# ScalarE seeds the accumulators of the state sums and of the down projection; one-pass transposes, 128-row broadcasts and new orders

## The edit

- D times u: the matrix `skip` and its matmuls go. ScalarE writes D times u into the sum's half of the bank ahead of each half of the channels (`seed_skip`), and the sums add onto it.
- x1: ScalarE copies it into the down projection's half of the bank (`seed_x1`) ahead of the first chunk. The result is then a plain copy out by ScalarE (`copy_result`); VectorE's addition goes.
- The two turns of normed activations carry `is_transpose=True`.
- `comb_parts`, `combT` and the selection matrix `csel` have 128 rows instead of 40.
- The shared banks are dealt anew, and the orders of all engines within a step are new. The first sequence goes through its convolution and projections ahead of the steps; the statistics of x are taken one step earlier; the exponentials of the router open ScalarE's step; the logarithm and the reciprocal root of the norms stand ahead of the decays of group 5.

```diff
-GATE_BANK = [0, 2, 1, 0, 0, 0, 0]
-UP_BANK = [1, 0, 2, 1, 1, 2, 1]
-
-EARLY = 4
-COMB_BANK = [0, 1, 0, 1, 0, 1]
+GATE_BANK = [0, 2, 2, 1, 0, 1, 2]
+UP_BANK = [1, 0, 0, 2, 2, 0, 2]
+
+COMB_BANK = [1, 1, 0, 1, 2, 0]
...
-        csel_rows = read[:].rearrange("p b j t -> p (b j t)")[0:LOW + EXPERTS, 0:ROUTED]
+        csel_rows = read[:].rearrange("p b j t -> p (b j t)")[:, 0:ROUTED]
...
-        skip = sb("skip", [P, HALVES, P])
...
-        csel = sb("csel", [LOW + EXPERTS, ROUTED], F32R)
+        csel = sb("csel", [P, ROUTED], F32R)
...
-        comb_parts = sb("comb_parts", [P, TILES, LOW + EXPERTS], F32R)
-        combT = sb("combT", [LOW + EXPERTS, T], F32R)
+        comb_parts = sb("comb_parts", [P, TILES, P], F32R)
+        combT = sb("combT", [P, T], F32R)
...
-        combT_ps = banks[1][0:LOW + EXPERTS, 0:T]
+        combT_ps = banks[2][:, 0:T]
         gate_ps = banks[2]
-        xnT_ps = banks[2][:, 0:T]
+        xnT_ps = banks[1][:, 0:T]
         conv_ps = banks[2]
-        g_ps = banks[2][0:GATES, 0:T]
-        z_ps = banks[2][:].rearrange("p (c t) -> p c t", c=HALVES)
-        xn2T_ps = banks[2][:, 0:T]
-
-
-        logit_ps = banks[2][:, 0:16].rearrange("p (j e) -> p j e", j=TILES)
-        marked_ps = banks[1][:, 0:TILES * (FILL + EXPERTS)].rearrange("p (j e) -> p j e", j=TILES)
-        inv_ps = banks[1][:, 36:38]
-        comb_ps = banks[1][:, 48:64].rearrange("p (j e) -> p j e", j=TILES)
+        g_ps = banks[0][0:GATES, 0:T]
+        z_ps = banks[0][:].rearrange("p (c t) -> p c t", c=HALVES)
+        xn2T_ps = banks[1][:, 0:T]
...
+            def seed_skip(n, half):
+                act.wait_ge(u_done, n + 1)
+                act.wait_ge(y_taken, HALVES * n + half)
+                act.activation(y_ps, u[n % RU][:, half, :], ACT.Identity,
+                               scale=skip_d[:, half:half + 1]).then_inc(y_seeded, 1)
+
+            def seed_x1(n):
+                act.wait_ge(x1_done, n + 1)
+                act.wait_ge(result_done, n)
+                if n == 0:
+                    act.wait_ge(sum_done, 18)
+                    act.wait_ge(y_taken, 4)
+                act.copy(down_ps, x1[n % 2][:].rearrange("p j d -> p (j d)")).then_inc(down_seeded, 1)
+
+            def copy_result(n):
+                act.wait_ge(down_mm, CHUNKS * (n + 1))
+                act.wait_ge(stored[n % 2], 16 * (n // 2))
+                act.copy(result[n % 2][:].rearrange("p j d -> p (j d)"), down_ps).then_inc(result_done, 1)
...
```

ScalarE, the new order of one step and of the start:

```diff
+            def body(k, on, later):
+                if on(-2):
+                    router_exps(k - 2)
+                if on(-2) or on(1):
                     act.preload_act_table_set("silu_and_others")
                 if on(-2):
+                    silu(k - 2, 0)
+                    silu(k - 2, 1)
+                if later(2):
+                    norm1(k + 2)
+                if on(-2):
+                    silu(k - 2, 2)
+                if on(0):
+                    seed_skip(k, 0)
+                if on(-2):
+                    silu(k - 2, 3)
+                if on(1):
+                    gate_silu(k + 1)
+                if on(0):
+                    act.preload_act_table_set("natural_log_exp_and_others")
+                    decays(k, 2)
+                if later(2):
+                    xn_high(k + 2)
+                if on(-2):
+                    copy_combT(k - 2)
+                if on(0):
+                    decays(k, 3)
+                if later(2):
+                    xn_low(k + 2)
+                if on(0):
+                    decays(k, 4)
+                if later(1):
+                    act.preload_act_table_set("softplus")
                 if on(2):
+                    act.wait_ge(xnT_low, k + 3)
+                if on(-2) and not on(2):
+                    act.wait_ge(silu_done, PAIRS * (k - 2) + 4)
+                if later(1):
+                    softplus(k + 1)
+                if on(-3):
+                    copy_result(k - 3)
+                if later(1):
+                    copy_delta(k + 1)
+                if on(-2):
+                    seed_x1(k - 2)
+                if k == -1:
+                    act.wait_ge(weights_ready, WEIGHTS)
                     act.preload_act_table_set("natural_log_exp_and_others")
                     decays(0, 0)
                     decays(0, 1)
                     act.preload_act_table_set("silu_and_others")
+                if later(2) or on(-2):
+                    act.preload_act_table_set("silu_and_others")
+                if later(2):
+                    conv_silu(k + 2)
+                if on(-2):
+                    silu(k - 2, 4)
+                    silu(k - 2, 5)
+                if on(0):
+                    seed_skip(k, 1)
+                if later(2):
+                    copy_g(k + 2)
+                if on(-2):
+                    silu(k - 2, 6)
+                if later(3) or on(-1) or on(0) or later(1):
                     act.preload_act_table_set("natural_log_exp_and_others")
+                if later(3) or on(-1):
+                    log_vars(k - 1)
+                    rstds(k - 1)
                 if on(0):
                     decays(k, 5)
                     decays(k, 6)
                 if on(-1):
+                    norm2(k - 1)
                 if on(0):
                     decays(k, 7)
                 if on(-1):
+                    xn2_high(k - 1)
+                if later(2):
+                    copy_z(k + 2)
+                if on(-1):
+                    xn2_low(k - 1)
+                if later(1):
                     decays(k + 1, 0)
                     decays(k + 1, 1)
 
...
+            log_vars(-4)
+            rstds(-4)
+            act.preload_act_table_set("silu_and_others")
+            norm1(0)
+            xn_high(0)
+            xn_low(0)
+            copy_weights()
+            act.preload_act_table_set("silu_and_others")
+            act.wait_ge(weights_ready, EARLY_WEIGHTS)
+            conv_silu(0)
+            copy_g(0)
+            act.preload_act_table_set("softplus")
+            act.wait_ge(z_mm, 1)
+            act.activation(delta_ps, z_ps, ACT.Softplus).then_inc(delta_done, 1)
+            act.wait_ge(delta_done, 1)
+            act.copy(dd[:, :, 0, :], delta_ps).then_inc(dd_done, 1)
+            act.preload_act_table_set("natural_log_exp_and_others")
+            steps(body)
...
```

VectorE, then TensorE:

```diff
-                    dve.tensor_tensor(result[n % 2][:].rearrange("p j d -> p (j d)"), down_ps,
-                                      x1[n % 2][:].rearrange("p j d -> p (j d)"), ALU.add).then_inc(result_done, 1)
...
-            for half in range(HALVES):
-                dve.tensor_scalar(skip[:, half, :], ident[:], skip_d[:, half:half + 1], None,
-                                  ALU.mult).then_inc(weights_ready, 1)
...
-                    if g == 0:
-                        pe.matmul(y_ps, skip[:, half, :], u[n % RU][:, half, :], start=True, stop=False,
-                                  skip_group_check=True)
...
-                    fresh = chunk == 0 and not on(0)
-                    for j in range(TILES):
-                        last = pe.matmul(down_ps[:, j * DIM:(j + 1) * DIM], features[0:r, chunk, j * P:(j + 1) * P],
-                                         ffn_down[0:r, chunk, :], start=fresh and j == 0, stop=(chunk == CHUNKS - 1),
-                                         skip_group_check=True)
...
+            def turn_xn(n):
+                pe.wait_ge(ln1_done, n + 1)
+                for j in range(TILES):
+                    last = pe.matmul(xnT_ps[:, j * P:(j + 1) * P], xn[:, j, :], ident[:], start=(j == 0), stop=False,
+                                     is_transpose=True, skip_group_check=True)
+                last.then_inc(xnT_mm, 1)
...
+            def turn_xn2(n):
+                pe.wait_ge(ln2_done, n + 1)
+                for j in range(TILES):
+                    last = pe.matmul(xn2T_ps[:, j * P:(j + 1) * P], xn2[:, j, :], ident[:], start=(j == 0), stop=False,
+                                     is_transpose=True, skip_group_check=True)
+                last.then_inc(xn2T_mm, 1)
...
+            def down(n, chunk):
+                r = rows(chunk)
+                if chunk in (0, 2):
+                    pe.wait_ge(h_done, PAIRS * n + chunk // 2 + 1)
+                elif chunk == NSH or chunk % 2 == 0:
+                    pe.wait_ge(hc_done, COMBS * n + (chunk - NSH + 1) // 2 + 1)
+                for j in range(TILES):
+                    last = pe.matmul(down_ps[:, j * DIM:(j + 1) * DIM], features[0:r, chunk, j * P:(j + 1) * P],
+                                     ffn_down[0:r, chunk, :], start=False, stop=(chunk == CHUNKS - 1),
+                                     skip_group_check=True)
+                last.then_inc(down_mm, 1)
...
```

TensorE, the new order of one step:

```diff
+            def body(k, on, later):
+                if on(-3):
+                    pe.wait_ge(hc_done, COMBS * (k - 3) + 6)
+                if on(-2):
```

(209 more changed lines are left out.)

1061 lines of the change are left out of this document (422 added, 639 removed).

## The computation

```
x1 = x + attn(layernorm(x))
out = x1 + ffn(layernorm(x1))

attn: u, o = split(x @ W_in.T)              # 256 + 256
      u = silu(causal_conv4(u) + conv_b)
      delta_lo, b, c = split(u @ W_gate.T)  # 64, 16, 16
      delta = softplus(delta_lo @ W_delta.T + delta_bias)
      h = exp(A * delta) * h + (delta * u) * b     # 256 channels x 16 states, over time
      y = sum_s(h * c) + D * u
      return (y * sigmoid(o) * o) @ W_out.T
ffn:  scores = softmax(x @ gate_w.T); the best 2 of 8, normed, times 2.5, give combine
      y = sum_e combine[e] * ((silu(x @ w_gate[e]) * (x @ w_up[e])) @ w_down[e])   # width 176
      return y + (silu(x @ sw_gate) * (x @ sw_up)) @ sw_down                       # width 352
```

## Baseline

| | |
|---|---|
| time, median of 3 runs | 1220.03 us (1216.91 to 1220.68) |
| span of the profiled execution | 1213.8 us |
| PE busy | 1121.7 us (92%) |
| PE weight loads busy | 918.1 us (76%) |
| DVE busy | 1069.3 us (88%) |
| ACT busy | 1003.7 us (83%) |
| POOL busy | 1068.8 us (88%) |
| DMA, 16 engines, share of the busiest queue | 37.0% |

### One profiled run, no edit

The page is one execution under the profiler, slowest core; times in us unless marked ns, Lnnn a source line. Parts: engine busy times, 40 slices in busy tenths (PEclk is TensorE's granted clock), DMA queues, the critical chain, the costliest instruction groups (busy, mean ns, idle before and its releaser), DMA issues. The chain is left out here.

```text
span 1213.8 us, 25690 instructions
## 1 busy us (share of the span) xinstructions
PE 1121.7 (92%) x9075; PEld 918.1 (76%) x9075; DVE 1069.3 (88%) x1702; ACT 1003.7 (83%) x2115; POOL 1068.8 (88%) x502
## 2 busy tenths in 40 slices
PE   5667999999999999999999999999999999998887
PEld 4445887787878778788887877778777778876676
DVE  5568999999998999999999999999999999998854
ACT  5878888988887898888889888888888888887642
POOL 3899999999998999999999999999999999998820
PEclk8768999999999999999999999999999999998899
DMA  7433444343334434324443433344343334433000
GB/s 195 121 96 81 111 110 110 85 115 85 83 104 108 106 89 115 87 79 107 112 111 80 115 93 78 103 111 111 80 115 102 80 92 110 107 94 91 5 6 9
DMA packets 71481, 115.05 MB, mean 95 GB/s; under 512 B 8173, under 2 KB 30394, under 8 KB 71354
## 3 DMA queue, kind: packets, MB, share of 16 engines
q1 hardware_dynamic: 71354, 113.42, 37.0%
HBM read 41.04 MB, written 5.24 MB: 38 GB/s over the span
## 5 line engine op out<-in xcount | busy, mean ns | idle before, releaser
L423 POOL TENSOR_TENSOR inject<-rep,bc 128x1024 f32<-128x1024 f32 x256 | 605.7, 2392 | 26.3 <-DMA rep<-dd 26.3
L433 POOL TENSOR_TENSOR read<-state,bc 128x1024 f32<-128x1024 f32 x192 | 453.4, 2384 | 11.7 <-DVE state L702 10.2
L702 DVE TENSOR_TENSOR_SCAN state<-decay_ps,inject 128x1024 f32<-128x1024 f32 x192 | 431.6, 2276 | 20.1 <-ACT decay_ps L526 19.3
L526 ACT ACTIVATE decay_ps<-rep,neg_a 128x255 f32<-128x255 f32 x1024 | 425.4, 461 | 8.2 <-DVE state L702 3.4
L1004 PE MATMUL acc_ps<-ffn_down,features 128*128 128x128 f32 (+1 forms) x1792 | 244.8, 281 | 0.5 <-DVE features L731 0.5
L1004 PEld LDWEIGHTS acc_ps<-ffn_down,features 128*128 128x128 f32 (+1 forms) x1792 | 220.3, 192 | 23.2 <-issue 6.6
L970 PE MATMUL work_ps<-xn2T_part,ffn_gate 128*128 128x256 f32 x1344 | 218.4, 299 | 5.8 <-ACT g_silu L513 3.0
L513 ACT ACTIVATE g_silu<-work_ps 128x512 f32<-128x512 f32 x224 | 134.6, 601 | 104.5 <-PE work_ps L970 93.3
L970 PEld LDWEIGHTS work_ps<-xn2T_part,ffn_gate 128*128 128x128 f32 x1344 | 179.4, 192 | 51.3 <-ACT g_silu L513 21.8
L979 PE MATMUL work_ps<-xn2T_part,ffn_up 128*128 128x256 f32 x1344 | 192.5, 283 | 0.0
L723 DVE TENSOR_TENSOR features<-g_silu,work_ps 128x512 f32<-128x512 f32 x224 | 150.0, 681 | 46.0 <-PE work_ps L979 45.4
(11 more groups left out here) (134 smaller groups left out, 1244.5 us busy)
## 6 DMA issues: line engine op xcount, KB each, us to landing
rep<-dd SPq DMA_DIRECT2D x256, 256.0 KB, 4.7
bc<-bc_rows SPq DMA_DIRECT2D x64, 512.0 KB, 4.8
x_in<-in_L_attn_x_dram SPq DMA_DIRECT2D x32, 128.0 KB, 2.1
out_dram<-result SPq DMA_DIRECT2D x32, 128.0 KB, 1.8
bc_rows<-g_sb SPq DMA_DIRECT2D x32, 32.0 KB
state<-in_L_ffn_w_gate_dram SPq DMA_DIRECT2D x1, 704.0 KB, 4.5
inject<-in_L_ffn_w_up_dram SPq DMA_DIRECT2D x1, 704.0 KB, 6.0
ffn_down<-in_L_ffn_w_down_dram SPq DMA_DIRECT2D x1, 704.0 KB, 7.2
```

The source lines that it names most:

```text
L423: pool.tensor_tensor(inject[:, at % RI], du_all, b_all, ALU.mult).then_inc(inject_done, 1)
L433: pool.tensor_tensor(read[:, at % RR], state[:, at % RS], c_all, ALU.mult).then_inc(read_done, 1)
L526: last = act.activation(decay_ps[:, at % 2, j, 1:T], rep[(HALVES * n + half) % RP][:, j, 0, 1:T], ACT.Exp, scale=neg_a[:, col:col + 1])
L702: dve.tensor_tensor_scan(to, decays, inject[:, at % RI].rearrange("p j t -> p (j t)"), 0.0, ALU.mult, ALU.add).then_inc(state_done, 1)
```

## Measured

The edit saved 3.5% of the run time.

| | before | after |
|---|---|---|
| time, median | 1218.47 us (4 runs, 1215.77 to 1220.68) | 1176.32 us (4 runs, 1174.62 to 1179.1) |
| ratio to before | | 0.9653, 95% interval 0.9623 to 0.9682 |
| span of the profiled execution | 1213.8 us | 1172.9 us |

What follows compares the result with a forecast made beforehand. The prediction took the kernel to be paced by engines other than GpSimd, TensorE's nearly full in-order queue first. 1.13 us less a sequence over about 31 periods gives 34 us; 1220 less 34 is 1186 us, 1166 to 1210 in 8 of 10.

Steps and rivals of the forecast that it cites:

- its 34 us for TensorE's work: Mid-run: skip matmuls (0.6 us) and half the norm turns (0.53) leave TensorE; 1.13 us a sequence over about 31 periods.
- the sum: Mid-run period falls from 35.3 to 34.2 us by TensorE's 1.13 us; VectorE's dropped addition is left out.
- GpSimd's wait for rstd: Mid-run, 1.27 us a sequence: log and rstd move ahead of four exponentials; wait shrinks as far as ScalarE waits less for TensorE.
- ScalarE can carry four more passes: Mid-run: four 128x256 passes at 0.36 us each add 1.45 us a sequence to ScalarE; fits, but only just.
- GpSimd's floor of 33.2 us: Mid-run: GpSimd's work is 0.94 of the 35.3 us period; the predicted 34.2 us stays above it.
- The 128-row broadcasts count as nothing: Broadcasts with 128 rows were counted as adding no time.
- The start and the drain stay as they are: Both ends of the run: start and 54 us drain, in which GpSimd has nothing left, were left unchanged.
- The rival: Mid-run: ScalarE's in-order queue sets the pace; late seeds and bank reuse cost 1.5 us against 1.1 won; slower had chance 0.11.

Runs made afterwards that it cites:

- its four variants: Kernel after with: TensorE's old work given back, 1198.41 us; turns alone given back, 1185.26; one VectorE product back behind scan 5, 1190.72; root behind group 5, 1177.35.

## Review

### Why the prediction was right on the whole and wrong in its mechanism

The forecast was faster, 1186 us; measured were 1176 us against 1218. The main cause of the result is that the period of a sequence is set by a loop from engine to engine, which the change shortened from 35.02 to 33.82 us; over 31 sequences that is 37 of the 42 us. It did so in two ways. With all of TensorE's old work put back into the new orders the kernel still took 1198.4 us, 20 us under the kernel before: so much is due to the orders, together with the new deal of the banks and the addition that VectorE lost, which were not tried apart. The other 22 us come from the work taken off TensorE, of which 0.71 of 1.13 us a sequence count in the new orders; of this work, the transposes alone were worth nothing in the old order and 9 us in the new one, and the skip products were not tried in the old order.

That the forecast lay within 10 us is in part luck: its 34 us for TensorE's work were 22, and the 20 us of the orders, for which it had nothing, more than made up for it.

- **TensorE, nearly full and in order, sets the pace, and the period follows its 1.13 us less work almost whole, 34 us.** This step failed. In the old order the one-pass transposes of the normed activations alone moved nothing (1221.4 us, ratio 1.0029 with 0.9994 to 1.0063), and in the new order the 1.13 us given back cost 22 us, 0.71 us a sequence. That TensorE was busy for 386 of 400 us told that it had little room, not that each of its instructions counted: in the old order the transpose of xn was followed by a wait for VectorE's routing (10.3 us over 17 sequences), which simply grew to 15.1. The size of the work was right for the weight loads, which are 35.5 us shorter over 32 sequences, 1.11 each.
- **What the sum had nothing for: the orders.** The loop runs from VectorE's scans of groups 5 to 7 over TensorE's gate and up products to ScalarE's silu of pair 3 of the experts, and over ScalarE's queue back to the decays of group 5 and its scan. The three stretches took 7.83, 7.67 and 19.52 us and take 6.65, 6.94 and 20.23. VectorE's two products of features and combine weights went from between the scans to ahead of them, where it has to wait for the decays anyway; with one of them put back the kernel took 1190.7 us, 14 us more, with no work added. TensorE's stretch lost the up products of pair 2 and a down product, which moved behind the silu of pair 3; that this makes the 0.73 us is read from the order of its rows and was not tried alone.
- **GpSimd's wait for rstd, the reciprocal root of the norms (1.27 us a sequence), shrinks.** It went to zero, and was worth next to nothing. With the root moved back behind the decays of group 5 in the new order the kernel took 1177.4 us, though GpSimd again waited for it, 16.1 us in a stretch of 600; its waits for the scans and for the transfer of delta, 14.1 us together, were gone instead. With the root moved ahead in the old order the kernel took 1253.0 us, 35 us more: the decays of group 5 and its scan came 0.94 us later in the loop, of which 0.49 us were ScalarE's wait for VectorE's variances, 29 us in all; the rest were steps at a lower granted clock. In the new orders VectorE has the variances ready, and the same place costs nothing.
- **ScalarE can carry four more passes, 30.7 to 32.1 us a sequence.** Right in size: the page has 1047.5 against 1003.7 us busy, 44 us over 32 sequences or 1.37 a sequence. Row by row the four are more: a seed with a scale took 0.48 us where 0.36 was counted, the two copies 0.39 and 0.37. They need not be free: the stretch of the loop in ScalarE's queue is the one that grew, by 0.71 us. How much of that is the seeds was not tried.
- **GpSimd's floor of 33.2 us stays under the period.** Right, but it is near: GpSimd is busy for 390 of 400 us.
- **The 128-row broadcasts count as nothing.** Agrees with 319 ns a product against 315; not tried alone.
- **The start and the drain stay as they are.** Up to the shift product at 92.93 us, which comes at 96.56 after, the start is 3.6 us longer; the drain behind GpSimd's last read is 5.7 us shorter, 47.6 against 53.3 (47.8 also with TensorE's work given back, so that doesn't come from it).
- **The rival, that the seeds come late and ScalarE becomes the pace (1232 us),** did not come true. ScalarE is busy for 376 of 400 us and its queue is the longest stretch of the loop, but its seeds hold TensorE at one place only, where it waits for the copy of x1, 9.0 us in a stretch of 600 or 0.5 a sequence:

```profile
PEld acc_ps L1110 <- ACT acc_ps L636: 9.0, 17, 0.5
```

The Trainium skill ("PSUM — Partial Sum Buffer", Terms) says that two engines on the same bank and quadrant at once are a collision. By this rule a seed in one half of the bank must keep TensorE's sums out of the other half. The kernel is written so, and in the trace TensorE stands there; no run here shows what happens without the wait. It is a price of such seeding that a sum of busy times doesn't hold.

### What to carry to other kernels

Where four engines are all over 85% busy in the middle of a run, don't price a change by the busy time it removes: find two or three marks that recur each step, write down the times between them, and ask in which of these stretches the removed or moved instruction stands. An edit outside the loop is worth nothing until the loop is shorter (the one-pass transposes: 0 us in one order, 9 in the other), and a move within a queue can be worth more than the work taken away: put an engine's free work into the wait that it has anyway, not between two links of the loop. A long wait of a busy engine is no proof that the wait costs anything: GpSimd's wait for rstd cost 1 us in the new order, and where it came or went, other waits of GpSimd went or came. And before a difference of a few us is put down to an edit, look for steps at a lower granted clock.

### What was not expected of the hardware

TensorE's granted clock fell in the middle of the run of the kernel before, in one step. Windows of the kernel before, two whole steps, then 5 us of the second (granted clock behind POOL's busy time):

```profile
337.90:373.30 35.40, 34.03 (x285) 27.98 (x285) 32.94 (x53) 30.63 (x66) 33.08 (x15) 1.00 0.37 97
373.30:410.35 37.05, 35.55 (x285) 29.50 (x285) 33.02 (x53) 30.60 (x66) 33.10 (x15) 0.95 0.39 96
...
380.00:385.00 5.00, 4.47 (x33) 3.42 (x32) 4.40 (x8) 3.65 (x8) 5.00 (x3) 0.73 0.01 3
```

The same instructions took 1.65 us longer in that step, and 0.73 in a window says that part of it ran at the lower level of 1.2 GHz and part at 2.4; TensorE had been busy for 34 of 35 us in the step ahead. Among the 27 middle steps of each profiled execution such steps came only with the old order: one in the kernel before, four with the one-pass transposes, ten with the root moved ahead, none with TensorE's sum of group 6 later and two with that and the transposes. The kernel after and its four variants had none. What made the clock fall isn't shown here.

A load of ScalarE's tables takes 1.28 us, five times a sequence in both kernels, 6.4 us of a period of 33.8 us after. The Trainium skill ("ScalarE: Activation LUTs", What ACT_TABLE_LOAD costs) gives about 1283 ns for the load and about 1380 ns of drain with it. The first agrees; of the second this trace shows nothing, as the load starts where one activation ends and the next starts where the load ends (timeline after):

```profile
621.04 0.59 ACT L600 ACTIVATE gate<-work_ps 128x512 f32<-128x512 f32 x1
...
621.65 1.28 ACT L673 ACT_TABLE_LOAD   x1
...
622.95 1.67 ACT L537 ACTIVATE decay_ps<-rep,neg_a 128x255 f32<-128x255 f32 x4
```
